# Routed rows sent two at a time behind the gate and up products of two blocks

## The edit

The 16 sends of a route block are no longer issued in one burst. Eight go out in the second half of the next shared block (units 2 and 3), two behind each gate and each up product, and eight in the first half of the block after that (units 0 and 1). GpSimd waits for the semaphore of the product before each group. For the last route block all 16 go out in units 2 and 3 of shared block 8, four behind each product. The inverse deviation of the next route block is computed behind unit 1 and not at the start of the block. Number and size of the sends are as before.

```diff
-                def send_rows(r):
-                    wait_apart(c, g_, (slots_cleared, 16 if clear_slots else 0), (slot_ready, r + 1))
-                    for j in range(TR):
-                        for k in range(K):
-                            g_.indirect_dma_start(
-                                out=xg, out_offset=bass.IndirectOffsetOnAxis(
-                                    ap=slot_now[r % HR][:, j * K + k:j * K + k + 1], axis=0),
-                                in_=hr[r % HR][:, j, :], in_offset=None, bounds_check=SLOTS - 1,
-                                oob_is_err=False).then_inc(rows_sent[r % HR], 16)
+                def send_rows(r, first, count):
+                    if first == 0:
+                        wait_apart(c, g_, (slots_cleared, 16 if clear_slots else 0), (slot_ready, r + 1))
+                    for at in range(first, first + count):
+                        j = at // K
+                        g_.indirect_dma_start(
+                            out=xg, out_offset=bass.IndirectOffsetOnAxis(ap=slot_now[r % HR][:, at:at + 1], axis=0),
+                            in_=hr[r % HR][:, j, :], in_offset=None, bounds_check=SLOTS - 1,
+                            oob_is_err=False).then_inc(rows_sent[r % HR], 16)
...
                 for b in range(NR + 1):
-                    if b + 1 < NR:
-                        inv_std(b + 1)
-                    if b >= 1:
-                        send_rows(b - 1)
+                    for u in range(UN):
+                        for half, full in enumerate((gate_full, up_full)):
+                            n = 2 * u + half
+                            if u < UN // 2 and 2 <= b:
+                                pool.wait_ge(full, b * UN + u + 1)
+                                send_rows(b - 2, TR * K // 2 + 2 * n, 2)
+                            if u >= UN // 2 and 1 <= b:
+                                pool.wait_ge(full, b * UN + u + 1)
+                                some = 4 if b == NR else 2
+                                send_rows(b - 1, some * (n - UN), some)
+                        if u == UN // 2 - 1 and b + 1 < NR:
+                            inv_std(b + 1)
                     if 1 <= b <= CLEARS:
                         clear_acc(b - 1)
```

## The program it belongs to

```python
logits = flat @ router_w.T
_, topk_idx = jax.lax.top_k(logits + router_bias, K)         # K = 4 of E = 64
...
slot = jnp.where(pos < CAP, pos, CAP)                        # CAP = 64 rows an expert
xg = flat[tok_table]
g = jnp.einsum('ecd,efd->ecf', xg, gate_w)
u = jnp.einsum('ecd,efd->ecf', xg, up_w)
y = jnp.einsum('ecf,edf->ecd', jax.nn.silu(g) * u, down_w)
out = jnp.zeros_like(flat).at[tok_table.reshape(-1)].add((y * w_table[..., None]).reshape(-1, d))
sg = jnp.einsum('nd,sfd->nsf', flat, sh_gate_w)
su = jnp.einsum('nd,sfd->nsf', flat, sh_up_w)
out = out + jnp.einsum('nsf,sdf->nd', jax.nn.silu(sg) * su, sh_down_w)
...
x = x + 0.5 * _L0_ffn_ref(_layernorm(x, axis=-1), ...)
x = x + _L0_attn_ref(_layernorm(x, axis=-1), ...)
x = x + 0.5 * _L0_ffn_ref(_layernorm(x, axis=-1), ...)
```

## Where the time went without the edit

| what | value |
|---|---|
| time, median of 3 runs | 2535.6 us (2533.71 to 8180.72) |
| profiled execution: its time, its span | 2534.95 us, 2533.0 us |
| TensorE matmul busy | 2357.8 us, 93% |
| VectorE, ScalarE, GpSimd busy | 1437.6 us, 953.8 us, 679.9 us |
| sends (indirect DMAs to the slots) | 2 x 128, median 980 and 981 ns, 2.4 us to landing (median) |
| first send of each phase, last send | 97.4 and 385.7 us; 1859.2 and 2147.7 us |
| TensorE's waits, 100 to 560 us | 3.3 us for the expert product on VectorE (2 times), 0.2 us for a transposed block |
| one matmul of gate or up, from start to start | 0.12 us |

### One profiled run, no edit

The page is one execution under the profiler, slowest core; times in us unless marked ns, Lnnn a source line. Parts: engine busy times, 40 slices in busy tenths (PEclk is TensorE's granted clock), DMA queues, the critical chain, the costliest instruction groups (busy, mean ns, idle before and its releaser), DMA issues. The chain is left out here.

```text
span 2533.0 us, 41905 instructions
## 1 busy us (share of the span) xinstructions
PE 2357.8 (93%) x16736; PEld 2075.8 (82%) x16736; DVE 1437.6 (57%) x3220; ACT 953.8 (38%) x1663; POOL 679.9 (27%) x527
## 2 busy tenths in 40 slices
PE   5999999999995899999999999996799999999997
PEld 4999998777784788888888888885699999777776
DVE  5767752222225677777777777775677774322221
ACT  4333332222215454554444545452433333222321
POOL 1344541111101122222222222221035454112111
PEclk9999999999996999999999999998899999999998
DMA  6634226787724111101111111101344331778868
GB/s 219 223 139 147 71 68 225 234 245 223 220 38 134 42 26 31 29 26 26 26 26 26 26 26 26 30 13 40 130 168 145 121 111 39 257 224 248 235 178 162
DMA packets 102755, 292.83 MB, mean 116 GB/s; under 512 B 22499, under 2 KB 22755, under 8 KB 91873
## 3 DMA queue, kind: packets, MB, share of 16 engines
q1 hardware_dynamic: 54944, 198.35, 22.7%
q0 software_dynamic: 47616, 91.79, 15.5%
HBM read 197.28 MB, written 151.80 MB: 138 GB/s over the span
## 5 line engine op out<-in xcount | busy, mean ns | idle before, releaser
L1267 PE MATMUL m_p_ab<-m_ht_hi,m_wi_hi 128*128 128x256 f32 (+1 forms) x1088 | 319.7, 294 | 15.2 <-ACT m_gate L1147 9.9
L1268 PE MATMUL m_p_ab<-m_ht_lo,m_wi_hi 128*128 128x256 f32 (+1 forms) x1088 | 309.4, 284 | 0.0
L1269 PE MATMUL m_p_ab<-m_ht_hi,m_wi_lo 128*128 128x256 f32 (+1 forms) x1088 | 308.8, 284 | 0.0
L1541 DVE SCALAR_TENSOR_TENSOR m_xt<-m_ssm,m_convw,m_xt 128x256 f32<-128x256 f32 x384 | 213.9, 570 | 39.9 <-ACT m_ssm L1172 30.8
L1267 PEld LDWEIGHTS m_p_ab<-m_ht_hi,m_wi_hi 128*128 128x128 f32 (+1 forms) x1088 | 201.8, 185 | 26.6 <-issue 14.3
L1268 PEld LDWEIGHTS m_p_ab<-m_ht_lo,m_wi_hi 128*128 128x128 f32 (+1 forms) x1088 | 201.5, 185 | 8.0 <-issue 5.1
L1269 PEld LDWEIGHTS m_p_ab<-m_ht_hi,m_wi_lo 128*128 128x128 f32 (+1 forms) x1088 | 201.7, 185 | 2.1
L1086 POOL TENSOR_TENSOR m_cdec<-m_cdec,m_ct 128x1024 f32<-128x1024 f32 x32 | 77.4, 2419 | 448.3 <-ACT m_cdec L1201 448.3
L353 POOL DMA_INDIRECT slot_rows<-hr_b,slot_now_b x128 | 134.7, 1052 | 64.2 <-issue 37.8
L353 POOL DMA_INDIRECT slot_rows<-hr_a,slot_now_a x128 | 134.6, 1052 | 64.2 <-issue 37.8
L557 PE MATMUL p_gate_a<-hts_hi_a,w_hi_a 128*128 128x256 f32 x512 | 148.1, 289 | 2.0 <-DVE hts_lo_a L812 2.0
(11 more groups left out here) (348 smaller groups left out, 6708.9 us busy)
## 6 DMA issues: line engine op xcount, KB each, us to landing
ew_a<-in_ew SPq DMA_DIRECT2D x32, 1536.0 KB, 7.1
ew_b<-in_ew SPq DMA_DIRECT2D x32, 1536.0 KB, 7.2
after_ffn<-zeros_a POOLq DMA_DIRECT2D x6, 2048.0 KB, 8.0
out<-zeros_b POOLq DMA_DIRECT2D x6, 2048.0 KB, 8.3
slot_rows<-zeros_a POOLq DMA_DIRECT2D x1, 8336.0 KB, 41.3
rows_a<-slot_rows SPq DMA_DIRECT2D x32, 260.5 KB, 8.4
rows_b<-slot_rows SPq DMA_DIRECT2D x32, 260.5 KB, 8.4
xr_a<-in_x SPq DMA_DIRECT2D x8, 1024.0 KB, 5.6
```

What stands on the lines that cost most here:

```text
L1267: t.matmul(out, l_hi, r_hi_, start=first, stop=False)
L1268: t.matmul(out, l_hi, r_lo_, start=False, stop=False)
L1269: return t.matmul(out, l_lo, r_hi_, start=False, stop=last)
L1541: ins_ = v.scalar_tensor_tensor(xt[:, m, :], ssm[:, m, i:i + BM], convw[:, m, i:i + 1], xt[:, m, :], ALU.mult, ALU.add)
```

## On the chip

The kernel now needs 0.82% more time.

The changed kernel takes 2554.5 us (median, 2551.8 to 2564.4), the kernel before 2536.1 us on the same chip: ratio 1.0082, 95% interval 1.0068 to 1.0096. It is 18.4 us slower by the medians. (The ratios in this document aren't ratios of medians, and differ from these by up to 0.13%.) The profiled execution has a span of 2551.3 us against 2533.0 us, 18.3 us more.

A forecast was written before the change was run, and what follows sets the result against it. The prediction took TensorE to bound the kernel while rows are sent and added only its 3.5 us wait at each phase's handover: 2535.6 + 2 x 3.5 = 2542.6 us. It predicted 2542 us, range 2535 to 2551 us.

The forecast's parts named there:

- TensorE is the bound while rows are sent: Stage sending routed rows: TensorE is busy in all 52 us, GpSimd has slack, so spreading sends gives no measurable gain.
- The last send starts at 390.3 us: End of the last route block: eight sends hang on block 8's last unit; first expert loads go out 4.6 us later.
- TensorE stands 3.5 us in each of the two phases: Handover to the experts: rows and weights land late, TensorE stands for 1 to 7 us, taken as 3.5, in both phases.
- The sum, 2535.6 + 2 x 3.5 = 2542.6 us: Whole kernel: the earlier time plus TensorE's 3.5 us wait at the handover of both feed-forward phases.
- Spreading the sends over the earlier blocks changes nothing on the path: Route blocks: spreading sends over two blocks frees nothing on the path, as GpSimd, which issues them, has slack.
- The slowdown named as a risk: Later expert pairs: lead not rebuilt, 31 further pairs in both phases wait 1 us each, 2605 us; clear slowdown chance 0.03.

## Afterwards

### Why the prediction was wrong

The prediction said 2542 us with a range of 2535 to 2551 us, a small loss; 2554.5 us was measured, 18.4 us over the kernel before. The main cause of the outcome is that the end of this kernel isn't set by TensorE but by DMA traffic that outlasts it: GpSimd adds each pair's output to DRAM, one add after the other, and 7.5 MB of merges wait for the last add. In the changed kernel the merges started 17.2 us late, TensorE ended 7.6 us late, and the span grew by 18.3 us. With the seven large merges left out of both kernels they took 2523.1 us before and 2529.6 us after: only 6.5 us remained of the 18.4 us. Both halves of the change feed this: the first load of expert rows, which waits for the last send of a phase (the handover), comes later, and the spread sends make the serial adds fall behind.

Step by step:

- TensorE is the bound while rows are sent, so the spread frees nothing: held. It was busy in all 52 us of a window at full clock, before and after.
- The last send starts at 390.3 us, and the first load is issued 4.6 to 5 us later than before: the direction held, the size didn't. The 16 sends of the last route block ran back to back from 373.8 us, since the eight sends of a unit take 10.3 us and the unit takes 8.5 us. The last started at 393.84 us, the load was issued 8.1 us later. The estimate took GpSimd's queue to be empty when the last gate product ended, at about 381.3 us.
- TensorE stands 3.5 us in each of the two phases, 7 us in all: the number held, by luck in part, as it was worked out from a load 3 us earlier than the real one. With a load 8.1 us late and landings up to 13.7 us the prediction's own working allows 4 to 10 us; but the first product waited for weights that took about 7.2 us (issued at 396.4 us, first product at 403.6 us), near the shortest landing that the prediction counted with. TensorE lost 3.9 us in the first phase and 7.6 us in both, against 6.5 us between the two kernels without their large merges. With only the last route block sent four at a time, and all others in bursts, the kernel took 5.4 us more than the one before (ratio 1.0027, 1.0002 to 1.0051).
- The sum, 2535.6 + 2 x 3.5 = 2542.6 us: this is the step that failed. It had one term, TensorE's wait, and took GpSimd to have slack. It put the chain of adds and merges at nothing, and this chain set the end already in the kernel before: without its large merges that kernel took 13.4 us less. In the changed kernel the chain started its merges 17.2 us late, and 10.7 of the 18.3 us lie behind TensorE's last product.
- Spreading the sends over the earlier blocks changes nothing on the path: failed too. With the first six route blocks still spread and the last send of the phase back where it was, TensorE was on time and the kernel still took 2545.4 us, 8.9 us more than the one before (ratio 1.0039, 1.0027 to 1.0052), with the merges 7.6 us late.
- The slowdown named as a risk, that each further pair of experts would hold TensorE for 1 us, didn't come: its waits for rows and weights were 3.1 us in the whole first phase.

How the adds fell behind is shown up to its last link. In the second phase the first add of a whole shared block (512 KB) took 6.7 to 7.0 us where the next 1.5 MB weight load was issued 1.6 us behind it, and 11.4 to 13.6 us where that load was 0.9 to 1.0 us behind. After such an add the next ones wait for each other and no longer for TensorE's results: 17 did in the second phase, 7 before. With the later weight loads cut to a twelfth, the changed kernel took 2541.8 us, and its merges were 5.6 us late with TensorE 5.8 us late: the adds kept up. The Trainium skill, in DMA: Bandwidth & Descriptors, section "Issuing engines are not separate DMA queues", says that DMAs started by different engines run on the same 16 DMA engines and interleave. The traces agree in so far as an add issued by GpSimd took 13.3 us with a full weight load of SyncE 0.9 us behind it, and 6.4 us in the changed kernel with small loads, the next of them 3.6 us behind. While that slow add ran, the DMA engines' share was 0.96 (from 2231 to 2241 us).

What shortens the distance from add to load is seen too. The add ahead of that first block add lands as long behind its weight load as before (9.0 us in the first phase of both kernels). But GpSimd issues the first block add of either phase 1.07 to 1.11 us behind that landing in all six kernels whose sends are spread, and 0.52 to 0.55 us behind it in all five that send the first seven route blocks in bursts; the later block adds follow theirs by 0.52 to 0.55 us in every kernel. What stays open is what GpSimd does in that half microsecond, and why the way it sent rows earlier moves it. The position of its instructions isn't the reason: with the bursts kept and its later instructions shifted by eight places by waits that hold nothing up, the kernel took 2535.2 us (ratio 0.9988, 0.9974 to 1.0002), and with the first six route blocks spread, the last send in time and the shift that comes with the spread taken back, 2549.2 us (ratio 1.0040, 1.0016 to 1.0064). That the load slows the add through the DMA engines, and not through the memory behind them, fits but isn't shown apart. The parts add up only roughly: 5.4 us for the late handover and 8.9 us for the spread (13.2 us with the shift taken back), against 18.4 us.

### What to carry to other kernels

Before you price a wait of the busiest engine, look at what runs after it stops. Here the profile's chain of waits ends with TensorE and VectorE, but the DMA share stays full until about 8 us before the end, and a change is then priced by when the last serial DMA is issued. If work is moved behind an engine's products, add up whether the queue is empty by then: eight sends of 1.28 us don't fit into a unit of 8.5 us. And leave room between an adding transfer that others wait for and the next large load: here 0.6 us less of it (0.98 and not 1.60 us) cost 4.4 us (11.4 and not 7.0 us).

### What the runs showed of the hardware

- The time of a 512 KB add to DRAM depends steeply on the next 1.5 MB load: 6.3 to 8.8 us with the load 1.33 to 5.2 us behind it, 9.7 to 13.6 us with 1.27 us or less, with a slope between. Seven adds with a load issued 0.8 to 3.1 us ahead of them and none soon behind took 8.1 to 10.4 us, 34 with no load near 6.5 to 8.2 us.
- GpSimd issued the block adds 0.52 to 0.55 us behind the landing that they waited for, but the first one of each phase 1.07 to 1.11 us behind it in the six kernels with the spread.
- The issue times of the adds are repeatable to 0.01 us from kernel to kernel: the fifth add of the first phase stood 2.06 or 2.07 us behind its load in the five kernels with bursts and 1.41 or 1.42 us in the six with the spread, whatever else was changed.
- The kernel before scattered from 2532.8 to 2544.0 us in one group of runs and, in the same group with its large merges left out, by 4.2 us (four runs). That the scatter lies in the adds and merges fits this but isn't shown.
- After TensorE stopped, its granted clock was 0.50, that is 1.2 GHz, in the windows from 2530 to 2550 us; this cost nothing here.
